# Five score banks instead of three in the last attention unit of a transformer layer

## The edit

In the last unit the scores use five banks in turn: the three of `pS` and banks 2 and 3 of the ring. From the last transposition of maxima ("swap") on, the ring goes round two banks, 0 and 1; they serve side groups, the "last" sums and the tail's share. Each use of the ring now looks up its bank and the use before it in that bank in tables; each score waits for the exponential of the score that held its bank before, and the first score in a lent bank waits for the ring's last use of it. No matmul, exponential or side group is added, dropped or reordered on any engine.

```diff
+    LAST_RING, LENT = 2, (2, 3)
+    lent_from = 1 + max(i for i, use in enumerate(ring_use) if use[0] == "swap")
+    ring_bank, ring_prev, held = [], [], {}
+    for i in range(len(ring_use)):
+        b = i % RING if i < lent_from else (i - lent_from) % LAST_RING
+        ring_bank.append(b)
+        ring_prev.append(held.get(b))
+        held[b] = i
+    lent_after = {b: max(i for i in range(lent_from) if ring_bank[i] == b) for b in LENT}
+    score_bank, score_prev, held = [], [], {}
+    for n in range(G * NS):
+        m = n - G * first_step[NU - 1]
+        b = m % (SBANKS + len(LENT)) if m >= 0 else n % SBANKS
+        score_bank.append(b)
+        score_prev.append(held.get(b))
+        held[b] = n
...
         def max_bank(x):
-            return pM[:, use_no[x] % RING, :]
+            return pM[:, ring_bank[use_no[x]], :]
+
+        def score(n):
+            b = score_bank[n]
+            return pS[:, b, :] if b < SBANKS else pM[:, LENT[b - SBANKS], :]
...
+        def need_score_bank(eng, n):
+            if score_prev[n] is not None:
+                eng.wait_ge(probs_ready, score_prev[n] + 1)
+            elif score_bank[n] >= SBANKS:
+                need_use_done(eng, lent_after[LENT[score_bank[n] - SBANKS]])
...
-                nc.scalar.activation(probs[:, n % PSLOTS, q0:CH], pS[:, n % SBANKS, q0:CH], ACT.Exp)\
+                nc.scalar.activation(probs[:, n % PSLOTS, q0:CH], score(n)[:, q0:CH], ACT.Exp)\
...
-                if n >= SBANKS:
-                    pe.wait_ge(probs_ready, n - SBANKS + 1)
+                need_score_bank(pe, n)
...
-                pe.matmul(pS[:, n % SBANKS, q0:CH], kst[0:R_END, sl, h, b:b + P],
+                pe.matmul(score(n)[:, q0:CH], kst[0:R_END, sl, h, b:b + P],
```

More of the change, by code:

```diff
@@ L341, in bank @@
             b = in_s_bank[number[g]]
-            return pM[:, use_no[("side", *g)] % RING, :] if b == 0 else pS[:, b - 1, :]
+            return pM[:, ring_bank[use_no[("side", *g)]], :] if b == 0 else pS[:, b - 1, :]
         x_in = sem("x_in")
@@ L414, in max_bank, with need_use_done @@
         def max_bank(x):
-            return pM[:, use_no[x] % RING, :]
+            return pM[:, ring_bank[use_no[x]], :]
+        def score(n):
+            b = score_bank[n]
+            return pS[:, b, :] if b < SBANKS else pM[:, LENT[b - SBANKS], :]
         def need_ring_bank(eng, x):
-            i = use_no[x] - RING
-            if i >= 0 and ring_use[i][0] == "turn":
+            if ring_prev[use_no[x]] is not None:
+                need_use_done(eng, ring_prev[use_no[x]])
+        def need_use_done(eng, i):
+            if ring_use[i][0] == "turn":
                 eng.wait_ge(max_free, turns_to[i + 1])
-            elif i >= 0 and ring_use[i][0] == "swap":
+            elif ring_use[i][0] == "swap":
                 eng.wait_ge(mT_ok, ring_use[i][1] + 1)
-            elif i >= 0 and ring_use[i][0] == "last":
+            elif ring_use[i][0] == "last":
                 eng.wait_ge(last_added, 1)
-            elif i >= 0:
+            else:
                 need_empty(eng, ring_use[i][1:])
+        def need_score_bank(eng, n):
[3 more added lines that the diff above has]
+                need_use_done(eng, lent_after[LENT[score_bank[n] - SBANKS]])
         def k_loads(n):
```

## What the kernel has to compute

```
x = x + attention(layernorm(x))          # softmax(q k^T / 4 + bias, causal) v, Wo, bo
h = layernorm(x)
x = x + (sigmoid(h w1q^T) * (h w2q^T)) w3q^T     # w1q, w2q, w3q in {-1, 0, 1}
```

## The kernel as it stood

| what | value |
|---|---|
| time, median of three runs | 629.21 us |
| the profiled execution's own time | 630.86 us |
| its span in the profile | 629.1 us |
| TensorE (PE) matmul busy | 593.5 us, 94% |
| VectorE (DVE) busy | 465.1 us, 74% |
| ScalarE (ACT) busy | 364.4 us, 58% |
| GpSimd (POOL) busy | 184.0 us, 29% |
| exponentials, 640 of them | 300.7 us busy, 547 ns each |
| score matmuls, 640 of them | 245.7 us busy, 403 ns each |

### Profiler output for the unedited kernel

The page is one execution under the profiler, slowest core; times in us unless marked ns, Lnnn a source line. Parts: engine busy times, 40 slices in busy tenths (PEclk is TensorE's granted clock), DMA queues, the critical chain, the costliest instruction groups (busy, mean ns, idle before and its releaser), DMA issues.

```text
span 629.1 us, 10829 instructions
## 1 busy us (share of the span) xinstructions
PE 593.5 (94%) x3452; PEld 365.8 (58%) x3452; DVE 465.1 (74%) x1206; ACT 364.4 (58%) x779; POOL 184.0 (29%) x394
## 2 busy tenths in 40 slices
PE   7888889999999999999999999999999999999987
PEld 5565456565657565655656565555555556556387
DVE  5978988677888776577897788788888888511177
ACT  3456457565554456666475465576676665676621
POOL 7646422362332241340212321203200400432500
PEclk9999999999999899999999999999999999999999
DMA  6885743651313116332141031173231210011001
GB/s 193 268 277 158 192 120 90 201 171 53 88 35 103 36 51 200 126 94 62 36 121 34 3 103 35 52 198 96 59 97 36 70 53 1 2 45 44 1 17 34
DMA packets 27452, 57.50 MB, mean 91 GB/s; under 512 B 5316, under 2 KB 14916, under 8 KB 23940
## 3 DMA queue, kind: packets, MB, share of 16 engines
q1 hardware_dynamic: 27396, 56.82, 31.6%
HBM read 40.69 MB, written 14.80 MB: 88 GB/s over the span
## 4 chain that ended last, share of the span: by engine, by line
PE 72%; DVE 16%; issue 5%; ACT 4%; POOL 1%; DMA 1%; ACTq 0%; POOLq 0%; DVEq 0%
PE pO L1132 19%; PE pS L1113 19%; PE pM L1092 16%; DVE pm L1302 5%; PE pM L1067 5%; DVE pM L1305 3%; PE pM L1000 3%; PE pM L1075 3%; ACT probs L915 2%; PE pM L1053 2%; PE pM L1008 2%; PE pS L1000 1%; PE pS L1067 1%; DVE work L1270 1%; DMA qst<-mT 1%
## 5 line engine op out<-in xcount | busy, mean ns | idle before, releaser
L915 ACT ACTIVATE probs<-pS 128x512 f32<-128x512 f32 (+3 forms) x640 | 300.7, 547 | 168.5 <-PE pS L1113 166.2
L1302 DVE TENSOR_REDUCE pm<-pM 128x1 f32<-128x512 f32 x384 | 239.2, 682 | 43.0 <-PE pM L1092 42.3
L1113 PE MATMUL pS<-qst,kst 128*128 128x512 f32 (+3 forms) x640 | 245.7, 403 | 7.2 <-ACT probs L915 4.6
L1092 PE MATMUL pM<-kst,qst 126*128 126x512 f32 (+3 forms) x640 | 228.8, 386 | 10.9 <-DVE pm L1305 4.4
L1113 PEld LDWEIGHTS pS<-qst,kst 128*128 128x128 f32 x640 | 119.0, 190 | 94.2 <-issue 47.5
L1092 PEld LDWEIGHTS pM<-kst,qst 126*128 126x128 f32 x640 | 120.0, 191 | 52.3 <-DVE pm L1302 14.9
L1305 DVE CUSTOM_DVE_ANT_0 pM<-pM,mask 128x128 f32<-128x128 f32 (+3 forms) x256 | 119.8, 524 | 36.5 <-PE pM L1092 36.2
L793 POOL TENSOR_SCALAR_AFFINE_SELECT probs<-probs 128x128 f32<-128x128 f32 x256 | 76.0, 309 | 221.5 <-ACT probs L915 213.9
L1132 PE MATMUL pO<-probs,vals 128*17 128x512 f32 (+3 forms) x1264 | 133.5, 540 | 0.0
L1132 PEld LDWEIGHTS pO<-probs,vals 128*17 128x17 f32 x1264 | 29.5, 97 | 65.0 <-issue 40.4
L1067 PE MATMUL pM<-x2T,wT 128*128 128x256 f32 x256 | 38.5, 292 | 1.5 <-DVE pm L1305 0.7
(11 more groups left out here) (154 smaller groups left out, 391.5 us busy)
## 6 DMA issues: line engine op xcount, KB each, us to landing
kst<-parts SPq DMA_DIRECT2D x78, 256.0 KB
qst<-parts SPq DMA_DIRECT2D x30, 256.0 KB, 3.9
parts<-qk_hl SPq DMA_DIRECT2D x28, 256.0 KB, 4.0
ctx_dram<-ctx_raw SPq DMA_DIRECT2D x15, 256.0 KB, 3.8
xin<-in_L_attn_x SPq DMA_DIRECT2D x5, 512.0 KB, 5.1
out<-work SPq DMA_DIRECT2D x8, 256.0 KB, 4.2
work<-ctx_dram SPq DMA_DIRECT2D x7, 256.0 KB
work<-rden_dram SPq DMA_DIRECT2D x7, 256.0 KB
```

The source lines that it names most:

```text
L915: nc.scalar.activation(probs[:, n % PSLOTS, q0:CH], pS[:, n % SBANKS, q0:CH], ACT.Exp)\
L1092: pe.matmul(max_bank(x)[:, 0:N], qst[0:R_MAX, u % QSLOTS, h, t * P:(t + 1) * P], kst[0:R_MAX, n % KSLOTS, h, 0:N], start=True, stop=True). ...
L1113: pe.matmul(pS[:, n % SBANKS, q0:CH], kst[0:R_END, sl, h, b:b + P], qst[0:R_END, u % QSLOTS, h, q0:CH], start=True, stop=True).then_inc(sc ...
L1302: nc.vector.tensor_reduce(dst, bank, AX.X, ALU.max).then_inc(max_free, 1)
```

## A guess before measuring

Last-unit scores wait for ScalarE to free one of three banks: 11.3 us of waits, less about 1 at the ends, 0.55 to 0.6 of it path, saves 5.5 to 6 us. Expected 623.7 us, between 622.2 and 626.6.

## On the chip

The edit saved 1.1% of the run time.

The changed kernel takes 623.38 us (median of four runs, 622.62 to 623.66) against 629.05 us for the kernel before (median of four, 628.58 to 631.59): a ratio of 0.9891, with a 95% interval of 0.9865 to 0.9917, or 5.7 us less. The profiled execution itself took 623.65 us.

The account below looks back on a forecast made before the run.

Parts of the forecast that it names:

- The main cause: Last unit: with three banks the fourth score in a row waits for an exponential; five banks save 5.5 to 6 us.
- the sum over all waits: Last unit: 11.3 us of score weight-load waits, about 1 at the ends excluded, 0.55 to 0.6 of 10.3 on the path.
- the two examples: Two last-unit double steps: with side groups, 0.6 of 0.80 us waited is path; without, weighted matmuls start about 1.1 us earlier.
- TensorE's own work as the floor: Last-unit double step with side groups: matmuls laid end to end give about 5.8 us, against 6.39 before.
- ScalarE as the floor without side groups: Last-unit double step without side groups: eight exponentials, 4.03 us, set the pace; weighted matmuls start about 1.1 us earlier.
- The ring of two: Two remaining ring banks should be enough: VectorE has read a side bank after 2.0 us, wanted again over 5 us later.
- The way to the other side: Last unit: later ScalarE delays tanh, about ten side groups wait some 1 us each; loss of 4 us, 633.2; slower 0.03.

## Afterwards

### Why the prediction met the time, and the step of it that failed

The prediction said 623.7 us, 5.5 us less than 629.2, and the kernel took 623.4, 5.7 less. The cause that it named is the one that the runs show. The step that turned the listed waits into a gain for the whole unit failed, and its number was met by luck; and the smaller ring, which the prediction took to cost nothing, cost 0.3 us.

**The main cause.** In the last unit a score matmul waited for a bank that ScalarE had not finished reading, and five banks let TensorE run ahead over side groups and weighted matmuls. Shown: the seven double steps of that unit (eight score matmuls each, the side groups between them and sixteen weighted matmuls) shrank from 43.05 to 37.13 us, by 5.92. With the five banks kept and only the old wait (for the exponential three scores before) put back, the kernel took 629.42 us, 0.9997 of the time before, and the double steps 43.02 us; with the ring cut to two banks and the scores left in three, 629.58 and 43.06 us. Neither the addresses nor the ring carries any of the gain; the wait does. The wait can't just be left out, since the next score would overwrite what ScalarE has yet to read. The Trainium skill gives a second reason: by "PSUM — Partial Sum Buffer", section "PSUM bank collisions raise a hardware error", two engines that touch the same bank and the same 32 partitions at once raise an error, and one guards by bank and these 32 partitions or, more simply, by bank. No run here shows that error; all keep the guard and change only how many banks it goes round.

**The step that failed: the sum over all waits.** The prediction took the 11.3 us for which the score weight loads of the unit were listed as waiting for ScalarE, left out 1 us at the unit's ends, and counted 0.55 to 0.6 of the remaining 10.3 as path, 5.5 to 6 us. The path gave 5.92, but not in that way:

- The share does not follow from the two examples that it was taken from. In the double step with two up groups 0.6 of 0.80 us waited was to be gained, which is 0.75; in the one without side groups 1.1 of 1.86 us (0.66 and four times 0.30), which is 0.59. By these shares the sum would have been 6.1 to 7.7 us.
- The 10.3 us held two times 0.85 us that are no wait for a bank but the gap of the weight loads behind the weighted matmuls, which keeps its length. The waits for a bank were some 8.5 us before and 1.5 after, so that 7.0 went away and were worth 5.92, a share of 0.84 (added up from the trace, wait by wait).
- The list after the change still shows 6.1 us: 1.5 in the last two double steps, at ScalarE's pace, 0.5 at the unit's first score, and 4.0 in the gaps behind the weighted matmuls, most of which the profile booked under "issue" before and now books under ScalarE.

So a list that was too long was taken at a share that was too low. The first score's weight load of one double step, in the timeline before and after, shows such a gap:

```profile
577.87 0.53 PEld L1113 LDWEIGHTS pS<-qst,kst 128*128 128x128 f32 x3 [0.85 <-issue]
```

```profile
572.70 0.53 PEld L1146 LDWEIGHTS pS<-qst,kst 128*128 128x128 f32 x3 [0.85 <-ACT probs L949]
```

The length is the same and the name another. What held was the measure of one double step each of two kinds, not the list of waits. A list like this tells where to look, and the distance between two fixed matmuls tells what it is worth.

**TensorE's own work as the floor.** The prediction laid the matmuls of a double step with two up groups end to end, from the trace before, and came to 5.8 us; it took 5.79. With the exponentials cut to half it stayed at 5.79, so ScalarE no longer holds it. Four banks give the same 5.80 and 5.78: for these steps the fifth bank is not needed.

**ScalarE as the floor without side groups.** The prediction let the weighted matmuls start 1.1 us earlier there; they start 0.97 us earlier (2.60 instead of 3.57 us after the first score), and the next double step, with shorter scores, gained 0.76. That ScalarE sets this pace was shown by halving its columns: 4.44 fell to 3.88 us. The eight exponentials of such a double step took 4.03 us in the trace before, 0.50 each. By the Trainium skill, "ScalarE: Activation LUTs", section "What ACT_TABLE_LOAD costs", one of 512 columns with immediate scale and bias takes 186 ns and 0.833 ns per column, less 93 ns when they follow each other, which gives an estimate of 0.52 us; the trace agrees to within 0.02 us.

**The ring of two.** The prediction put its cost at nothing, since VectorE has read a side bank 2.0 us after the group's first matmul and it is wanted over 5 us later. In the last unit that holds: no side group waits for its bank there. Not foreseen was the step before it: the new ring starts in the bank of the last swap, and the transposition behind it waits 0.30 us for VectorE's copy. With the ring begun in the other bank the distance from the swap to the weighted matmuls fell back from 1.35 to 1.03 us. It costs 0.3 of the 5.9 us.

**The way to the other side**, tanh and reads so late that the side groups wait for their banks, did not come about, though it began to. VectorE's read of a double step's first up group came no later than before (573.51 to 575.13 us, as 578.67 to 580.29: 1.62 us after the group's first matmul). That of the second one, which stands behind its tanh on ScalarE, came 1.97 to 2.46 us after it instead of 1.51 to 1.57. With the next use of the bank over 5 us away nothing waited for it.

### What to carry to other kernels

When a stage ends one of its uses of PSUM, its banks can be lent to the ring whose wait stands on the path; here two banks of eight, for 16 steps of 160, were worth 5.6 us. Lend only where the lender is idle: one bank moved from the ring to the scores in every unit, and two in the last, took the kernel from 629.4 to 667.6 us, and in its trace the maxima wait 45 us more for VectorE and the scores 20 us less. Price such a change by the distance between two fixed instructions of a step, and let a new, smaller ring begin in a bank that has been free the longest, which was worth 0.3 us here, in the trace.

### What the runs showed of the hardware

Two profiles of kernels that are the same up to the last swap reach it at different times: the kernel before at 543.17 us, the changed one at 541.28. The granted TensorE clock in two windows of the first (us, busy time of PE, PEld, DVE, ACT, POOL, clock, share and rate of the DMA engines), and in the same windows of the second:

```profile
212.00:216.00 4.00, 2.66 (x11) 1.58 (x10) 3.78 (x18) 2.34 (x5) 1.66 (x4) 0.99 0.48 136
216.00:220.00 4.00, 4.00 (x23) 2.70 (x27) 2.41 (x11) 0.98 (x2) 0.29 (x1) 0.58 0.01 2
```

```profile
212.00:216.00 4.00, 2.66 (x12) 1.62 (x12) 3.77 (x19) 2.12 (x5) 1.67 (x4) 1.00 0.52 137
216.00:220.00 4.00, 4.00 (x32) 2.27 (x31) 2.40 (x10) 1.26 (x3) 0.29 (x1) 1.00 0.00 1
```

After the same 2.66 us of matmuls in four the first was granted 0.58 of the clock in the next four, for most of the time the lower of the two levels (1.2 GHz), and the second the full 2.4 GHz; they show 23 and 32 matmuls. A clock of 0.58 over 4 us means some 3.4 us at the half level, which by itself would cost about 1.7 us (an estimate from this row), nearly all of the 1.89 us that are not the change's. Eleven traces at hand, all but that of the kernel with four score banks throughout, are of kernels that are the same up to the last swap, and they bear it out. The four that reach it between 543.10 and 543.32 us (the kernel before and three with five banks) were granted 0.57 to 0.59 in the second window; the six that reach it between 541.24 and 541.63 us (four with lent score banks and two with the waits of before) were granted the full clock there. So the 1.89 us are none of the change's. One execution of the kernel that lends the banks six scores earlier and begins the ring in the other bank was granted the full clock throughout (mean 1.000), reached the swap at 539.01 us and had a span of 618.6 us, another of the same kernel 622.8 us at a mean of 0.991. Executions of one kernel thus differ by some 4 us through the clock granted far from the change, more than several of the effects looked at here; why it fell in one and not in the other after the same work is not shown. The effects were read inside the last unit, where the clock was 1.00 before and after the change.
